# The last group's attention and routings first, expert tiles in halves between them, and filler matmuls in TensorE's waits

## What was changed

In the final part, `z2T` and the gate stand before the second output projection, and `ranks` of routing A stands between its halves, so `choose` and `count` of routing A come before `h2_out(part, 1)` on VectorE. `fqk1_out` and `rows_in` move from VectorE to ScalarE; `full_tiles`, `experts_of` and a new `shifts` (split off `slots`) stand where VectorE waited for GpSimd's roots. `up` and `down` can be issued in halves. Second halves of `mid` for tiles 2 to 6 also go to ScalarE. The rings' lists of uses follow the new order.

```diff
 TensorE, part "last"
+            score.wait_empty(pe, last, "tableA")
+            keep_busy(22, score.bank(last, "tableA"))   # each: one matmul of 128x128 by 128x128 constants
             turn_rows(last, "hnT", z1, norm["1"]["out"], last.f)
+            keep_busy(4, score.bank(last, "tableA"))
             fqk(last)
             table("tableA", 1, EARLY_TILES, EARLY)
             fscores(last)
             fvalues(last)
+            turn.wait_empty(pe, last, "t0")
+            keep_busy(16, turn.bank(last, "t0"))
             turn_in(0)
-            up(0)
-            turn_in(1)
-            up(1)
-            turn_probs(last, "f", 0, last.f)
-            turn_in(2)
-            down(0)
-            fmix_values(last, 0)
-            turn_probs(last, "f", 1, last.f)
-            up(2)
-            fmix_values(last, 1)
-            fout(last, 0)
-            turn_in(3)
-            down(1)
-            fout(last, 1)
-            up(3)
-            turn_rows(last, "z2T", z2, norm["2"]["out"], last.f)
-            turn_in(4)
-            down(2)
-            gate(last)
-            up(4)
-            ranks("ranksB", 2, TILES)
-            turn_in(5), down(3), up(5), turn_in(6), down(4), up(6), down(5)
-            table("tableB", 2, TILES, LATE)
-            down(6)
-            turn_in(EARLY)
+            up_half(0, 0)
+            turn_probs(last, "f", 0, last.f)
+            up_half(0, 1)
+            turn_in(1)
+            fmix_values(last, 0)
+            turn_probs(last, "f", 1, last.f)
+            fout(last, 0)
+            up_half(1, 0)
+            fmix_values(last, 1)
+            up_half(1, 1)
+            fout(last, 1)
+            turn_in(2)
+            down(0)
+            turn_rows(last, "z2T", z2, norm["2"]["out"], last.f)
+            up_half(2, 0)
+            gate(last)
+            up_half(2, 1)
+            turn_in(3)
+            down_half(1, 0)
+            ranks("ranksB", 2, TILES)
+            down_half(1, 1)
+            up(3)
+            turn_in(4)
+            down(2)
+            up(4)
+            table("tableB", 2, TILES, LATE)
+            for n in range(5, EARLY):
+                turn_in(n), down(n - 2), up(n)
+            down(5)
+            turn_in(EARLY)
+            down(6)
             up(EARLY)
             turn_in(EARLY + 1)
 TensorE, part "final"
                     out_proj(part, 0)
+                    if part.kind == "final":
+                        turn_rows(part, "z2T", z2, norm["2"]["out"], f)
                     mix_values(part, 1)
...
+                if part.kind == "final":
+                    gate(part)
+                    out_proj(part, 1, midway=lambda: ranks("ranksA", 1, EARLY_TILES))
 VectorE, part "last"
             moments("u", last.f)
-            choose(Part("final"), EARLY_TILES)
+            full_tiles()
             normed("u", u, h2, last.f)
...
             moments("1", last.f)
-            count("ranksA", EARLY_TILES)
+            experts_of(0, EARLY)
+            shifts(EARLY_TILES, True)
             normed("1", z1, u, last.f)
-            full_tiles()
-            experts_of(0, EARLY)
             slots("ranksA", EARLY_TILES, EARLY, True)
             place(EARLY_TILES, EARLY)
-            fqk1_out(last)
             look_up("tableA", 0, EARLY)
             for r in range(STRIPS):
                 minus_max("f", of_strip(r), r, last, strip_ring[r], f"fs{r}", last.f)
-            rows_in(0)
-            for r in range(STRIPS):
-                row_sums("f", of_strip(r), r, last.f)
-            rows_in(1)
+                if r > 0:
+                    row_sums("f", of_strip(r - 1), r - 1, last.f)
+            row_sums("f", of_strip(STRIPS - 1), STRIPS - 1, last.f)
...
 ScalarE, part "last"
+            def rows_in(n):
+                turn.wait_full(act, last, f"t{n}")
+                for k in range(KH):
+                    ins = act.activation(slot_inT[:, k], bank[:, k * P:(k + 1) * P], ACT.Identity,
+                                         scale=column("ln2_g", k), bias=column("ln2_b", k))
+                ins.then_inc(turn.emptied_of(last, f"t{n}"), 1)
+                ...
+                act.activation(b1_now[:, n % 2], columns[...], ACT.Copy).then_inc(b1_ready, 1)
...
+            for n in range(EARLY, SLOT_TILES):
+                mid_half(n, 0)
+                if n + 1 < SLOT_TILES:
+                    rows_in(n + 1)
 GpSimd, part "last": gathers of the late tiles
-            for n in range(2, 6):
-                store(n)
-                if n < 5:
-                    base(n + 2)
-            for n in range(EARLY, EARLY + ROW_BUFFERS):
+            for n in range(3, 5):
+                base(n)
+                store(n - 2)
+            for n in range(EARLY, EARLY + 2):
                 gather(n)
+            for n in range(5, EARLY):
+                base(n)
+                gather(n + ROW_BUFFERS)
+                store(n - 2)
             base(EARLY)
+            store(5)
             store(6)
```

More of the change, by code:

```diff
@@ L300, in vit_tower @@
             ("pT11", "c", 1), ("z2T", "f", 1), ("zT0", "n", 1), ("zT1", "n", 1)],
-            last=[("hnT", "f", 1), ("t0", "m", 1), ("t1", "m", 1), ("fpT00", "f", 2), ("fpT01", "f", 2), ("t2", "m", 1),
-                  ("fpT10", "f", 2), ("fpT11", "f", 2), ("t3", "m", 1), ("z2T", "f", 1)]
-            + [(f"t{n}", "m", 1) for n in range(4, SLOT_TILES)])
+            last=[("hnT", "f", 1), ("t0", "m", 1), ("fpT00", "f", 2), ("fpT01", "f", 2), ("t1", "m", 1), ("fpT10", "f", 2),
+                  ("fpT11", "f", 2), ("t2", "m", 1), ("z2T", "f", 1)]
+            + [(f"t{n}", "m", 1) for n in range(3, SLOT_TILES)])
         proj = Ring(nc, ctx, "proj", [
@@ L603, in _ @@
                 gather(n)
-            pool.wait_ge(b2_landed, 16)
-            base(0)
-            for r in range(2):
+            for r in range(STRIPS):
                 scale_probs("f", of_strip(r), r, last.f)
             bo_to_u(last)
[L609 to L618, removed]
+            pool.wait_ge(b2_landed, 16)
+            for n in range(2):
+                base(n)
+                gather(n + ROW_BUFFERS)
             root("2", last.f)
             keep_residual(last)
-            for n in range(2, 6):
-                store(n)
-                if n < 5:
-                    base(n + 2)
-            for n in range(EARLY, EARLY + ROW_BUFFERS):
+            base(2)
+            gather(6)
+            store(0)
+            for n in range(3, 5):
+                base(n)
+                store(n - 2)
+            for n in range(EARLY, EARLY + 2):
                 gather(n)
+            for n in range(5, EARLY):
+                base(n)
+                gather(n + ROW_BUFFERS)
+                store(n - 2)
             base(EARLY)
+            store(5)
             store(6)
@@ L727, in x2_out, with then, by_expert, choose @@
                     .then_inc(proj.emptied_of(part, f"wo{j}"), 1)
+            last = Part("last")
+            steps = [0]
+            def then(ins):
+                steps[0] += 1
+                ins.then_inc(route, 1)
+                dve.wait_ge(route, steps[0])
+            def by_expert(tile, tiles):
+                return tile[:, 0:EXPERTS * tiles].rearrange("p (e t) -> p e t", e=EXPERTS)
+            def choose(part, tiles):
+                for j in range(2):
+                    mix.wait_read(dve, part, f"gate{j}")
+                shape = [P, tiles, EXPERTS]
+                logits, cand, best, lowest = logits_all[:, 0:tiles], r_cand[:, 0:tiles], r_max[:, 0:tiles], r_first[:, 0:tiles]
+                numbers = iota_expert[:].unsqueeze(1).broadcast_to(shape)
+                then(dve.tensor_reduce(best, logits, AX_X, ALU.max))
+                then(dve.tensor_tensor(cand, logits, best.unsqueeze(2).broadcast_to(shape), ALU.is_lt))
+                then(dve.scalar_tensor_tensor(cand, cand, float(EXPERTS), numbers, ALU.mult, ALU.add))
+                then(dve.tensor_reduce(lowest, cand, AX_X, ALU.min))
+                dve.tensor_tensor(by_expert(chosen, tiles).rearrange("p e t -> p t e"), lowest.unsqueeze(2).broadcast_to(shape),
+                                  numbers, ALU.is_equal).then_inc(chosen_ready, 1)
@@ new lines, in count @@
+            def count(step, tiles):
+                score.wait_full(dve, last, step)
+                totals = score.bank(last, step)[:, 256:256 + EXPERTS * tiles]
+                incl = r_incl[:, 0:EXPERTS * tiles]
+                then(dve.tensor_tensor_scan(incl, ones[:, 0:EXPERTS * tiles], totals, 0.0, ALU.mult, ALU.add))
+                then(dve.tensor_tensor(r_excl[:, 0:EXPERTS * tiles], incl, totals, ALU.subtract))
+                then(dve.tensor_reduce(r_count[:], by_expert(score.bank(last, step)[:, 256:], tiles), AX_X, ALU.add))
@@ new lines, in experts_of @@
+            def experts_of(first, tiles):
+                shape = [P, tiles, EXPERTS - 1]
```

(141 more changed lines are left out.)

225 lines of the change are left out of this document (86 added, 139 removed).

## The computation

```python
# 32 images of 64 tokens: 2048 tokens of 256 values
h = h0 + attn(_layernorm(h0))            # 16 heads of 64
u = _layernorm(h)                        # what the second block gets
hn = _layernorm(u) * ln1_g + ln1_b
q, k, v = hn @ wq + bq, hn @ wk + bk, hn @ wv + bv      # 16 heads of 16
attn = softmax(q @ k.T / sqrt(16))       # per image and head
x = u + (attn @ v) @ wo + bo
hn2 = _layernorm(x) * ln2_g + ln2_b
idx = argmax(hn2 @ gate_w + gate_b)      # one of 8 experts per token
y = relu(hn2 @ w1[idx] + b1[idx]) @ w2[idx] + b2[idx]   # 256 -> 1024 -> 256
return h + x + y
```

## The kernel as it stood

| | before |
|---|---|
| median of 3 runs | 723.02 us (722.27 to 725.21) |
| the profiled execution, its own time | 724.99 us |
| its span | 723.2 us |
| TensorE (PE) busy | 662.5 us, 92% |
| VectorE (DVE) busy | 368.0 us, 51% |
| ScalarE (ACT) busy | 221.1 us, 31% |
| GpSimd (POOL) busy | 197.7 us, 27% |
| mean granted TensorE clock | 0.964 of full speed |

### Its profile

The page is one execution under the profiler, slowest core; times in us unless marked ns, Lnnn a source line. Parts: engine busy times, 40 slices in busy tenths (PEclk is TensorE's granted clock), DMA queues, the critical chain, the costliest instruction groups (busy, mean ns, idle before and its releaser), DMA issues.

```text
span 723.2 us, 16359 instructions
## 1 busy us (share of the span) xinstructions
PE 662.5 (92%) x6507; PEld 542.8 (75%) x6507; DVE 368.0 (51%) x920; ACT 221.1 (31%) x454; POOL 197.7 (27%) x266
## 2 busy tenths in 40 slices
PE   1697999999999999999999999996888989999995
PEld 1574785886886787688588588675787979999994
DVE  0235258457646846835844854777543733333331
ACT  0213235424523624533542453351221101111110
POOL 2152004204212310410420421230432152243412
PEclk9989999999999999999999999997799979999998
DMA  7961040041022013023004000002993499999500
GB/s 181 315 186 26 17 116 3 31 110 21 29 86 44 29 44 87 0 65 95 0 29 129 1 29 1 2 31 69 381 376 135 144 382 377 382 366 347 186 16 1
DMA packets 47255, 88.02 MB, mean 122 GB/s; under 512 B 2782, under 2 KB 35071, under 8 KB 45296
## 3 DMA queue, kind: packets, MB, share of 16 engines
q1 hardware_dynamic: 42672, 76.55, 32.8%
q0 software_dynamic: 3632, 9.37, 3.9%
q10 hardware_dynamic: 912, 1.57, 0.8%
HBM read 74.89 MB, written 13.50 MB: 122 GB/s over the span
## 4 chain that ended last, share of the span: by engine, by line
PE 78%; DVE 10%; DMA 4%; issue 3%; ACT 2%; POOL 1%; ACTq 0%; DVEq 0%; POOLq 0%
PE proj L1254 37%; PE score L1254 11%; PE proj L1318 6%; PE proj L1269 6%; PE turn L1367 3%; DVE max_f L662 3%; PE mix L1403 3%; PE mix L1385 2%; PE score L1336 2%; PE score L1353 2%; DVE fprobs L664 1%; DMA patches<-patch_rows 1%; DVE sum_f L669 1%; ACT probsT L1069 1%; PE turn L1280 1%
## 5 line engine op out<-in xcount | busy, mean ns | idle before, releaser
L1254 PE MATMUL proj<-zT,qk_w 128*128 128x256 f32 x512 | 119.1, 387 | 1.4 <-ACT zT L1069 1.4
L1254 PEld LDWEIGHTS proj<-zT,qk_w 128*128 128x128 f32 x512 | 96.6, 193 | 17.0 <-issue 2.0
L1254 PE MATMUL proj<-slot_inT,stream_w 128*128 128x128 f32 x736 | 89.6, 282 | 4.4 <-DVE slot_inT L964 4.4
L1254 PEld LDWEIGHTS proj<-slot_inT,stream_w 128*128 128x128 f32 x736 | 88.6, 198 | 6.4 <-DVE slot_inT L964 5.5
L1254 PE MATMUL score<-stream_w,midT 128*128 128x256 f32 x368 | 87.8, 394 | 0.0
L1254 PEld LDWEIGHTS score<-stream_w,midT 128*128 128x128 f32 x368 | 71.5, 199 | 9.7
L1224 ACT ACTIVATE midT<-proj,b_now 128x128 f32<-128x128 f32 x92 | 26.3, 369 | 144.6 <-PE proj L1254 144.6
L508 POOL TENSOR_TENSOR fprobs<-fprobs,rsum_f 128x512 f32<-128x512 f32 x32 | 32.7, 1043 | 126.4 <-DVE rsum_f L671 126.4
L1318 PE MATMUL proj<-v_w,zT 128*64 128x512 f32 x256 | 60.0, 601 | 2.9 <-DVE qkT L695 2.9
L1254 PE MATMUL proj<-out_w_sb,oT 128*128 128x256 f32 x256 | 59.8, 387 | 1.4 <-ACT h L1069 0.6
L595 POOL DMA_INDIRECT tower_out<-slot_out,token_of x23 | 25.3, 1099 | 117.9 <-DVE slot_out L990 113.3
(11 more groups left out here) (193 smaller groups left out, 1058.6 us busy)
## 6 DMA issues: line engine op xcount, KB each, us to landing
stream_w<-in_L_ffn_w SPq DMA_DIRECT2D x46, 1024.0 KB, 12.3
image_rows<-in_x SPq DMA_DIRECT2D x8, 768.0 KB, 5.3
patches<-patch_rows SPq DMA_DIRECT2D x7, 768.0 KB, 4.3
features<-patches SPq DMA_DIRECT2D x14, 384.0 KB, 4.9
kept_rows<-kept SPq DMA_DIRECT2D x8, 512.0 KB, 2.8
qkv_raw<-in_L_attn_W_qkv SPq DMA_DIRECT2D x2, 1536.0 KB, 8.4
tok_w_sb<-in_L_tok_W SPq DMA_DIRECT2D x2, 768.0 KB, 10.7
out_w_sb<-in_L_attn_W_out SPq DMA_DIRECT2D x1, 1024.0 KB, 12.5
```

The lines of the kernel that those rows point to most:

```text
L1254: ins = pe.matmul(out_ap, lhsT, rhs, start=(n == 0), stop=(n == len(pairs) - 1))
```

## Measured

The kernel now needs 1.2% less time.

| | before | after |
|---|---|---|
| median of 4 runs | 723.33 us (722.27 to 725.21) | 714.09 us (713.63 to 714.66) |
| ratio, 95% interval | | 0.9877 (0.9852 to 0.9903) |
| profiled execution, its own time | 724.99 us | 714.66 us |
| its span | 723.2 us | 712.9 us |
| mean granted TensorE clock | 0.964 | 0.977 |

The change takes 9.2 us off by the medians and 10.3 us by the two spans: clear of the noise, and 1.2% of the time. 706.5 us had been forecast, in a range of 701.5 to 713.0, so the measured time lies above the range. In what follows, a granted clock of 1.00 is TensorE's level of 2.4 GHz and 0.50 that of 1.2 GHz; a value between them is a mean over a window that holds both.

A forecast was written before the change was run, and what follows sets the result against it. TensorE's order was taken to set the end: the first late down moves from 606.31 to 590 us with the pace behind it unchanged, so 723.0 - 16.2, about 706.8, stated as 706.5 us, range 701.5 to 713.0.

The forecast's parts named there:

- The step that failed: Behind the row maxima: 49.2 us of tiles and some 12.5 us of other work, tiles priced at full-clock pace.
- The end is set by TensorE's order, the late tiles keep their pace, and only their start moves: Kernel's end: 16 late tiles keep up 3.57 and down 3.46 us; only their start, 606.31 us before, moves.
- In the kernel before, TensorE waits for the 6.44 us of the late gather: Ahead of the late tiles, old kernel: first late gather issued at 588.00 us, TensorE waiting for its 6.44 us.
- The table of routing A (table A), TensorE's second visit for that routing, 2.3 us earlier: Routing A, losing choose and count ahead of its table: table 2.3 us before its old 505.86 us.
- The filler keeps the clock up, so the row maxima come at 509.6: Second attention: filler in the waits for the roots keeps the clock up; row maxima about 509.6 instead of 513.77 us.
- 8.6 us from the row maxima to the first up, which comes at 518.2: Before the first expert tile: interleaved sums cost 2.5 us towards ScalarE's rows_in; first up about 518.2 against 519.84 us.
- From the first up, 49.2 us of tiles, 12.5 us of other work and 1.5 us of waits, 63.2 us in all: Early tiles: seven of 7.03 us, some 12.5 us other work, 1.5 us waits; first late up at 581.4 us.
- Table B near 555 to 559, gather hidden: Routing B: its table comes near 555 to 559 us, so the late gather hides under the remaining tiles.
- Two ups and a wait for rows, 8.6 us: Start of late tiles: two ups (7.1 us) and one wait for rows (1.5 us) before the first late down.
- The rival, ScalarE's rows_in making TensorE wait in each late tile: 16 late tiles: rows_in behind relu halves costs 1.1 us each, 17.6 us, about 724 us; thought unlikely, slower 0.03.
- The forecast's 590 for the first late down: Start of the late tiles: first late down at 590 us, 16 us before the old 606.31 us.

## Review

### Why the prediction was right in direction and 7.6 us too low

The measured outcome is 714.09 us against 723.33, a ratio of 0.9877 (0.9852 to 0.9903); 706.5 had been forecast, in a range of 701.5 to 713.0. The main cause of the gain is that TensorE reaches the first of the 16 late expert tiles 10.3 us earlier, at the same pace behind it. Two things bring that: the new order shortens the stretch of the early tiles by 10.4 us, and the filler matmuls, put into TensorE's waits so that its clock stays up, win back most of what the order loses ahead of it. The new order without the fillers took 719.72 us (0.9951 of the kernel before). Its trace shows both sides of the order: from the first expert tile's first product (the first up) to the first late tile's second product (the first late down) it needs 76.1 us instead of 86.5, but ahead of that stretch it loses 5 us: the second output projection ends 1.6 us later, and from there to the first up it is 32.0 instead of 28.6 us, with TensorE idle and then mostly at half clock. The fillers take that last stretch back to 28.4 us; the time falls from 719.72 to 714.09.

In the old order 25 fillers ahead of routing A's table brought nothing: 725.36 us (1.0026). There the table waits for VectorE, which is ready 14.6 us behind the end of the output projection with and without fillers; the shorter projections only made TensorE wait 2.4 us, and the table behind that wait ran at low clock, 5.05 us. In the new order VectorE is ready 11.9 us behind that point. Without fillers the projections of the second attention end 15.1 us behind it (they take 6.30 us), with fillers 12.1 (3.72 us), so there their time is on the path.

Of what the order brings, the part that hides the gather of the late tiles' rows is worth 3.3 us net: with the table of routing B and the gathers put back the kernel took 717.34 us and waited 4.1 us for the rows. No run puts the scaling of the gathered rows (`rows_in`) back on VectorE, or the halves of up and down back together, so what each of these brings is not shown.

The step that failed is a term of the forecast's sum: all of TensorE's work from the row maxima on was taken at full clock. The clock fell to half at both routing tables, which cost 0.8 us ahead of the row maxima, up to half a microsecond more in the fillers behind them, and 3.0 us at table B. Beside it, 1.5 us that had no term went to the later end of the output projection. Point by point:

- **The end is set by TensorE's order, the late tiles keep their pace, and only their start moves.** Right: 116.9 us from the first late down to the end in both kernels.
- **In the kernel before, TensorE waits for the 6.44 us of the late gather.** Misread: it was idle for 1.0 us of them. For the rest it ran the last early down at low clock, 6.63 us. In the old order with 25 fillers that down took 3.70 and the wait 3.9 us: the same 7.6 us. So, as far as these traces show it, the low clock at table B came onto the path when the gather was hidden.
- **The table of routing A (table A), TensorE's second visit for that routing, 2.3 us earlier.** It came 1.0 us earlier, at 504.82 instead of 505.86. The forecast left out that the gate and the ranks (routing A's first visit to TensorE), moved ahead of and into the second output projection, delay its end by 1.5 us, and with it everything that starts from that projection's result. Counted from that end, the table is 2.5 us earlier.
- **The filler keeps the clock up, so the row maxima come at 509.6.** They came at 512.14. The clock was 1.00 up to 510 us, right through the projections, and then fell to half all the same, in the middle of the score matmuls, and stayed there till about 516. This is the first half of the step that failed. With both tables' matmuls 128 columns wide the clock stayed up and the maxima came 18.6 instead of 19.4 us behind the end of the output projection: the fall is 0.8 us of the 2.5, the later table 1.3, and about 0.5 us of work between table and maxima was priced too low.
- **8.6 us from the row maxima to the first up, which comes at 518.2.** 9.0 us, and 521.12. Half a microsecond of it is the third group of fillers, which ran partly at half clock and ended after ScalarE was ready; the rest is as forecast, and the delay is the one of the step above.
- **From the first up, 49.2 us of tiles, 12.5 us of other work and 1.5 us of waits, 63.2 us in all.** It took 66.2 us. The waits were 0.2 us. The miss is again the clock: table B took 4.27 us and the down behind it 5.76, where the run with wide tables took 3.57 and 3.46, together 3.0 us. With wide tables and 27 fillers ahead of the first tile, where the clock was 1.00 throughout, the same stretch took 62.9 us: the sum was right for full clock. With both tables 128 columns wide the falls went away and the kernel took 711.63 us, 2.5 us less than the change and inside the forecast range.
- **Table B near 555 to 559, gather hidden.** Right: 558.81, and no wait for late rows.
- **Two ups and a wait for rows, 8.6 us.** 8.75 us.
- **The rival, ScalarE's rows_in making TensorE wait in each late tile.** It did not happen: one wait of 0.9 us ahead of the second late up, and in the steady stretch up, turn and down follow each other without one.

The forecast's 590 for the first late down is 16.3 us before 606.31 (written as 16.2); measured are 10.3. Of the difference 2.9 us went to the later first up, 3.0 to the low clock at table B, 0.15 to the last step. Another 1.1 us lies between spans and medians, as the profiled execution of the kernel before was 1.7 us above its median and the one after only 0.6. The remaining half microsecond is in the base (723.33 instead of 723.0) and in rounding 706.8 down to 706.5.

What stays open is why the clock falls at a table. Table B, the up ahead of it and the down behind it follow each other without idle time, and the short wait behind table A, 1.2 us, is there in the run with wide tables too, so idle time alone is not what sets these falls off. Five traces have a table B of 16 columns. In three (the kernel before, the change, the change without fillers) the down behind it ran at low clock, 6.63, 5.97 and 4.72 us in the timeline; in two (table B put back, the old order with fillers) it took 3.70. So the narrow table does not bring a fall each time, and two traces with wide tables are few to say that those never do. The times are firmer ground (710.51 to 712.42 against 713.63 to 714.66 us), and so is the mean granted clock of the executions: 0.984 to 0.990 in all eight with wide tables, 0.977 to 0.980 in the four of the change. The traffic of weights does not bring the falls by itself: the DMA share was 1.02 to 1.11 in the windows of low clock and 1.04 to 1.07 in the same places of the run with wide tables, where the clock was 1.00. The Trainium skill, page "TensorE: Matmul & The Clock Gate", section "What's actually happening", says that "the default state is throttled, and activity releases the throttle". The runs agree where TensorE stood idle: without fillers the granted clock went from 1.00 to 0.50 within the idle time after the output projection. The fall at table B in the change came with no idle time around it in the profile.

### What to carry to other kernels

Fillers for TensorE's clock pay where TensorE's own work ends last; check first which engine the next join waits for. Here 25 of them in the old order, where VectorE's work ended last, were worth nothing, and 42 in the new order 5.6 us. A low clock that lies inside a wait costs nothing until the wait is taken away: in the traces here, hiding the gather of rows put 3 us of it on the path. So when a stretch is summed for a forecast, don't take all of it at full clock because the waits are gone: here the clock fell at busy tables of narrow matmuls, and padding them to 128 columns gave 2.5 us. In the traces, 16 fillers that had covered the wait at the lower clock left 2.6 us of it open once the clock stayed up, and 27 brought that back to 0.9; the medians of these two runs don't differ.

### What the runs showed of the hardware that was not expected

Widening table B's matmuls from 16 to 128 columns made the table shorter, 3.57 instead of 4.27 us in the chain, since the clock did not fall within it. At full clock both forms cost nearly the same: in the timeline the narrow one was busy for 3.64 us where the clock held, the wide one for 3.74. Table A shows why. These are its weight loads and matmuls, first with 7 columns, then with 128:

```profile
504.63 3.20 PEld L1252 LDWEIGHTS score<-r_codes,fprobs 128*128 128x128 f32 x28 [0.21 <-DVE fprobs L835]
504.65 3.27 PE L1252 MATMUL score<-r_codes,fprobs 128*128 128x7 f32 x28
...
505.44 3.20 PEld L1253 LDWEIGHTS score<-r_codes,fprobs 128*128 128x128 f32 x28 [0.21 <-DVE fprobs L836]
505.46 3.37 PE L1253 MATMUL score<-r_codes,fprobs 128*128 128x128 f32 x28
```

The loads alone are busy for 3.20 us in both, and 121 more columns add 0.10 us to the matmuls.

The clock can fall and come back while TensorE is busy throughout: in the change it was 0.50 to 0.53 from 510 to 516 us and 0.50 from 562 to 568, with busy time at 2.00 of 2.00 us in each window of 2 us. Ahead of the first fall TensorE had been idle for 1.2 us; ahead of the second it had been busy without a gap from 552 us on.
